# Expert stage of a one-core attention and mixture-of-experts kernel: tiles of 128 rows in place of 256, and a bias sum moved into the attention stage

## The diff under test

- Tiles of 128 rows: NT goes from 35 to 63 (8,960 to 8,064 padded rows). Each step has one gather, one scatter, and two transposes; a first-layer matmul now has 128 moving columns, a second-layer matmul still 256.
- Each of the four pairs of first-layer blocks has its own PSUM bank and its own float32 buffer after Gelu. The transposed rows have two banks, the second-layer results two.
- The high half of the transposed rows is now written by ScalarE; the low half stays on VectorE. Both halves of the inner layer stay on VectorE.
- TensorE's order in a step: second-layer block 0, first-layer blocks 0 and 1, then second- and first-layer blocks in turn.
- The addition of `ln_b` to `X` moves to GpSimd's steps of the attention stage.

```diff
-TS = 256
+TS = 128
 NT = (2 * B * S + E * (TS - 1)) // TS
...
             if split_next:
                 if not isinstance(i, int) or i >= 0:
                     split_context(i + 2, u)
+            if judge:
+                if isinstance(i, int) and i == 4:
+                    pool.wait_ge(loaded["fixed"], 32)
+                pool.wait_ge(n_made, i - 3)
+                nc.gpsimd.tensor_tensor(X[:, i - 4, :], X[:, i - 4, :], ln_b[:], ALU.add).then_inc(shifted, 1)
...
-    xr = sb("xr", [P, 2, SUB, D], F32)
-    xt = sb("xt", [P, 2, 2 * HALVES, TS], F16)
-    g = sb("g", [P, 2, 2 * TS], F32)
...
+    xr = sb("xr", [P, 2, D], F32)
+    xt = sb("xt", [P, 2, 2 * HALVES, P], F16)
+    g = sb("g", [P, FP, 2, P], F32)
...
-    tb = ps("tb", [P, HALVES * TS], F32)
-    hb = [ps(f"hb{k}", [P, 512], F32) for k in range(2)]
-    yb = [[ps(f"yb{u}{s}", [P, 512], F32) for s in range(SUB)] for u in range(2)]
+    tb = [ps(f"tb{u}", [P, 512], F32) for u in range(2)]
+    hb = [ps(f"hb{n}", [P, 512], F32) for n in range(FP)]
+    yb = [ps(f"yb{u}", [P, 512], F32) for u in range(2)]
...
     @block.tensor
+        def widen(f, e, i, u):
+            n = f // 2
+            if f == 0:
+                pe.wait_ge(x_lo, i + 1)
+            if f % 2 == 0:
+                reached(pe, h_gelu[n], i)
+            out = hb[n][:, (f % 2) * P:(f % 2 + 1) * P]
+            cols = slice(f * P, (f + 1) * P)
             for a in range(HALVES):
+                MM(out, w1h[:, e, a, cols], xt[:, u, a, :], start=(a == 0), stop=False)
+                MM(out, w1h[:, e, a, cols], xt[:, u, HALVES + a, :], start=False, stop=False)
+                last = MM(out, w1l[:, e, a, cols], xt[:, u, a, :], start=False, stop=(a == HALVES - 1))
+            if f % 2 == 1:
+                last.then_inc(h_done[n], 1)
+
+        def narrow(f, e, i, u):
+            if f % 2 == 0:
+                pe.wait_ge(h_lo[f // 2], i + 1)
+            if f == 0:
+                reached(pe, y_out, i - 1)
+            out = yb[u][:, 0:D]
+            MM(out, hh[:, u, f, :], w2h[:, e, f, :], start=(f == 0), stop=False)
+            MM(out, hh[:, u, f, :], w2l[:, e, f, :], start=False, stop=False)
+            last = MM(out, hl[:, u, f, :], w2h[:, e, f, :], start=False, stop=(f == FC - 1))
+            if f == FC - 1:
+                last.then_inc(y_done, 1)
...
+            if turn:
+                pe.wait_ge(rows_in[w], by_parity(i + 1, w))
+                reached(pe, x_lo, i)
+                for a in range(HALVES):
+                    last = nc.tensor.transpose(tb[w][:, a * P:(a + 1) * P], xr[:, w, a * P:(a + 1) * P], ident[:])
+                last.then_inc(turned, 1)
             if second:
+                narrow(0, e2, i - 1, w)
+            if first:
+                widen(0, e1, i, u)
+            if first:
+                widen(1, e1, i, u)
+            if second:
+                narrow(1, e2, i - 1, w)
+            if first:
+                widen(2, e1, i, u)
...
     @block.scalar
+        def gelu(n, e, i):
+            act.wait_ge(h_done[n], i + 1)
+            reached(act, h_lo[n], i)
+            for k in range(2):
+                last = nc.scalar.activation(g[:, n, k, :], hb[n][:, k * P:(k + 1) * P], ACT.Gelu,
+                                            bias=b1[:, e, 2 * n + k:2 * n + k + 1], scale=1.0 / WE)
+            last.then_inc(h_gelu[n], 1)
...
+            if first:
+                gelu(1, e1, i)
+            if turn:
+                act.wait_ge(turned, i + 2)
+                reached(act, h_done[FP - 1], i)
+                nc.scalar.copy(xt[:, w, 0:HALVES].rearrange("p q n -> p (q n)"), tb[w][:, 0:HALVES * P]).then_inc(x_hi, 1)
+            if first:
+                gelu(2, e1, i)
...
     @block.vector
+            if load:
+                dve.wait_ge(turned, i + 2)
+                V.tensor_copy(take_now[:, w:w + 1], column(take, i + 3)).then_inc(take_set, 1)
+            if first:
+                dve.wait_ge(h_gelu[0], i + 1)
+                reached(dve, y_done, i - 1)
+                V.tensor_copy(hh[:, u, 0:2, :], g[:, 0]).then_inc(h_hi[0], 1)
+            if first:
+                dve.wait_ge(h_hi[0], i + 1)
+                V.tensor_tensor(hl[:, u, 0:2, :], g[:, 0], hh[:, u, 0:2, :], ALU.subtract).then_inc(h_lo[0], 1)
...
             if turn:
                 dve.wait_ge(x_hi, i + 2)
+                V.tensor_tensor(xt[:, w, HALVES:].rearrange("p q n -> p (q n)"), tb[w][:, 0:HALVES * P],
+                                xt[:, w, 0:HALVES].rearrange("p q n -> p (q n)"), ALU.subtract).then_inc(x_lo, 1)
...
+            if second:
                 dve.wait_ge(put_set, i)
                 dve.wait_ge(y_done, i)
...
+                V.scalar_tensor_tensor(ys[:, w, :], yb[w][:, 0:D], 1.0 / WE, b2[:, e2, :], ALU.mult, ALU.add).then_inc(y_out, 1)
+            if first:
+                dve.wait_ge(h_hi[3], i + 1)
+                V.tensor_tensor(hl[:, u, 6:8, :], g[:, 3], hh[:, u, 6:8, :], ALU.subtract).then_inc(h_lo[3], 1)
```

More of the change, by code:

```diff
@@ L107, in attention_block @@
     bo_all = sb("bo_all", [S, D], F32)
+    ln_b = sb("ln_b", [S, D], F32)
     mask_add = sb("mask_add", [S, T], F32)
@@ L225, in attention_block @@
         "rs_out", "at_out", "att_out", "xb_out", "x2_out", "st_out"))
+    shifted = sem("shifted")
     varied, rooted, refined = sem("varied"), sem("rooted"), sem("refined")
@@ L266, in _ @@
         sp.dma_start(X[:, first:B, :], x_rows[:, first:B, :]).then_inc(loaded["x"], 16)
-        sp.dma_start(keep_all["fixed"][:], t["fixed"]).then_inc(loaded["fixed"], 16)
+        for dst, src in ((keep_all["fixed"][:], t["fixed"]), (ln_b[:], t["ln_b"].to_broadcast([S, D]))):
+            sp.dma_start(dst, src).then_inc(loaded["fixed"], 16)
         def step(i, u, project, find, attend, output, norm, judge, split_next, load_next):
@@ L346, in _ @@
         sp.wait_ge(w_stored, 16 * B)
-        sp.wait_ge(loaded["fixed"], 16)
+        sp.wait_ge(loaded["fixed"], 32)
     @block.gpsimd
@@ L410, in _ @@
         split_steps(pool, step)
+        pool.wait_ge(shifted, B)
     @block.scalar
@@ L1228, in expert_block @@
     w1h, w1l, w2h, w2l = (keep[n] for n in ("w1h", "w1l", "w2h", "w2l"))
-    tile_expert, take, put, X = (keep[n] for n in ("tile_expert", "take", "put", "X"))
-    SUB = TS // P
+    tile_expert, take, put = (keep[n] for n in ("tile_expert", "take", "put"))
+    FP = FC // 2
     ident = sb("ident3f", [P, P], F32)
@@ L1234, in expert_block @@
     b2 = sb("b2", [P, E, D], F32)
-    ln_b = sb("ln_b", [S, D], F32)
-    xr = sb("xr", [P, 2, SUB, D], F32)
-    xt = sb("xt", [P, 2, 2 * HALVES, TS], F16)
-    g = sb("g", [P, 2, 2 * TS], F32)
     warm = sb("warm", [P, 1], F32)
[L1240 to L1244, removed]
-    tb = ps("tb", [P, HALVES * TS], F32)
-    hb = [ps(f"hb{k}", [P, 512], F32) for k in range(2)]
@@ L1258, in expert_block @@
-    y_done, y_out = sem("y_done"), sem("y_out")
-    y_stored = [sem(f"y_stored{u}") for u in range(2)]
-    take_set, put_set = sem("take_set"), sem("put_set")
+    xr = sb("xr", [P, 2, D], F32)
+    xt = sb("xt", [P, 2, 2 * HALVES, P], F16)
+    g = sb("g", [P, FP, 2, P], F32)
+    hh = sb("hh", [P, 2, FC, P], F16)
+    hl = sb("hl", [P, 2, FC, P], F16)
+    ys = sb("ys", [P, 2, D], F32)
+    take_now = sb("take_now", [P, 2], U32)
+    put_now = sb("put_now", [P, 2], U32)
+    tb = [ps(f"tb{u}", [P, 512], F32) for u in range(2)]
@@ new lines, in expert_block @@
+    hb = [ps(f"hb{n}", [P, 512], F32) for n in range(FP)]
+    yb = [ps(f"yb{u}", [P, 512], F32) for u in range(2)]
+    ident_in, loaded = sem("e_ident_in"), sem("e_loaded")
+    take_set, turned, x_hi, x_lo, put_set, y_done, y_out = (sem("e_" + n) for n in (
+        "take_set", "turned", "x_hi", "x_lo", "put_set", "y_done", "y_out"))
+    rows_in, y_stored = ([sem(f"{n}{u}") for u in range(2)] for n in ("rows_in", "y_stored"))
+    h_done, h_gelu, h_hi, h_lo = ([sem(f"{n}{k}") for k in range(FP)] for n in ("h_done", "h_gelu", "h_hi", "h_lo"))
@@ L1262, in expert_block, with column @@
     block = ctx.enter_context(nc.Block())
     def by_parity(b, u):
-        return (b - u) * 8 * SUB + 16 * SUB
-    def blocks(index, i):
-        return index[:, i * SUB:(i + 1) * SUB] if isinstance(i, int) else index[:, bass.ds(i * SUB, SUB)]
+        return (b - u) * 8 + 16
+    def column(index, i):
+        return index[:, i:i + 1] if isinstance(i, int) else index[:, bass.ds(i, 1)]
     @block.sync
@@ L1273, in _ @@
         sp.dma_start(ident[:], t["ident"]).then_inc(ident_in, 16)
-        sp.dma_start(ln_b[:], t["ln_b"].to_broadcast([S, D])).then_inc(loaded, 16)
         sp.dma_start(b1[:], t["b1"]).then_inc(loaded, 16)
@@ L1279, in _ @@
     def _(pool):
-        def counted(i):
-            return i if isinstance(i, int) else pool.to_reg(i)
         def gather(i, u):
-            if not isinstance(i, int) or i >= 2:
-                taken = counted(i)
-                pool.wait_ge(loaded, 48)
-                pool.wait_ge(take_set, taken)
```

(149 more changed lines are left out.)

## What the kernel has to compute

```python
def _L0_ffn_ref(hidden_states, router_w, router_b, w1, b1, w2, b2, ln_w, ln_b):
    ...
    flat = hidden_states.reshape(-1, h)                # 3584 rows of 256
    logits = flat @ router_w.T + router_b
    topk_vals, topk_idx = jax.lax.top_k(logits, TOP_K)   # TOP_K = 2 of 8
    topk_w = jax.nn.softmax(topk_vals, axis=-1)
    out = jnp.zeros_like(flat)
    for e in range(n_exp):
        cw = jnp.sum(jnp.where(topk_idx == e, topk_w, 0.0), axis=-1)
        y = jax.nn.gelu(flat @ w1[e].T + b1[e], approximate=False)   # 256 -> 1024
        y = y @ w2[e].T + b2[e]                                      # 1024 -> 256
        out = out + y * cw[:, None]
    out = out.reshape(b, s, h) + hidden_states
    return _layernorm(out, ln_w, ln_b)
...
x = x + _L0_xattn_ref(_layernorm(x, axis=-1), ctx_1024, ctx_1024, mask_1x1xSxS2_ik0, ...)
x = x + _L0_ffn_ref(_layernorm(x, axis=-1), ...)
```

## The kernel as it stood

| | before |
|---|---|
| median of 3 runs | 1155.74 us (1154.42 to 1156.99) |
| profiled execution, its own time | 1160.04 us |
| span in the trace | 1158.2 us |
| TensorE (PE) busy | 990.8 us, 86% |
| VectorE (DVE) busy | 822.4 us, 71% |
| ScalarE (ACT) busy | 543.5 us, 47% |
| GpSimd (POOL) busy | 436.0 us, 38% |
| mean granted TensorE clock | 0.936 |

### Its profile

The page is one execution under the profiler, slowest core; times in us unless marked ns, Lnnn a source line. Parts: engine busy times, 40 slices in busy tenths (PEclk is TensorE's granted clock), DMA queues, the critical chain, the costliest instruction groups (busy, mean ns, idle before and its releaser), DMA issues. The chain is left out here.

```text
span 1158.2 us, 32890 instructions
## 1 busy us (share of the span) xinstructions
PE 990.8 (86%) x10598; PEld 805.4 (70%) x10599; DVE 822.4 (71%) x2470; ACT 543.5 (47%) x1241; POOL 436.0 (38%) x428
## 2 busy tenths in 40 slices
PE   2599999999999999999983149999999999999271
PEld 1267677777777777777762138888888888888151
DVE  6877677888888888888865945666666666665268
ACT  1256676677677677677652013232323232322142
POOL 4332323433423433433400423444454444442264
PEclk9789999999999999999997569999999999999586
DMA  9645567667667766667623421111111111210794
GB/s 238 160 139 153 161 173 196 174 170 196 181 165 195 192 163 192 187 163 195 176 80 127 176 81 42 42 54 45 45 54 41 50 50 41 54 47 20 162 233 137
DMA packets 131273, 149.17 MB, mean 129 GB/s; under 512 B 37324, under 2 KB 117016, under 8 KB 130072
## 3 DMA queue, kind: packets, MB, share of 16 engines
q1 hardware_dynamic: 124504, 130.18, 41.4%
q0 software_dynamic: 6720, 18.36, 5.2%
HBM read 94.03 MB, written 54.35 MB: 128 GB/s over the span
## 5 line engine op out<-in xcount | busy, mean ns | idle before, releaser
L599 DVE CUSTOM_DVE_ANT_0 sa<-sa,mask_add 112x375 f32<-112x375 f32 x512 | 276.0, 563 | 99.1 <-PE sa L812 97.0
L1404 ACT ACTIVATE g<-hb,b 128x256 f32<-128x256 f32 x280 | 117.6, 471 | 268.7 <-PE hb L1368 268.7
L428 ACT ACTIVATE pt<-sb 125x448 f32<-125x448 f32 x384 | 199.7, 536 | 48.1 <-PE sb L831 47.0
L812 PE MATMUL sa<-stack 96*112 96x375 f16 x512 | 153.7, 331 | 30.7 <-DMA stack<-spill 27.5
L1366 PE MATMUL hb<-xt,w1h 128*128 128x256 f16 x560 | 153.6, 274 | 1.7 <-DVE xt L1427 1.7
L1434 DVE CAST hh<-g 128x512 f16<-128x512 f32 x140 | 66.2, 473 | 123.2 <-ACT g L1404 123.2
L1367 PE MATMUL hb<-xt,w1h 128*128 128x256 f16 x560 | 153.5, 274 | 0.0
L1368 PE MATMUL hb<-xt,w1l 128*128 128x256 f16 x560 | 153.5, 274 | 0.0
L1382 PE MATMUL yb<-w2h,hl 128*128 x560 | 152.6, 273 | 0.0
L1380 PE MATMUL yb<-w2h,hh 128*128 x560 | 152.6, 273 | 0.0
L1381 PE MATMUL yb<-w2l,hh 128*128 x560 | 152.6, 273 | 0.0
(11 more groups left out here) (234 smaller groups left out, 2214.5 us busy)
## 6 DMA issues: line engine op xcount, KB each, us to landing
stack<-spill SPq DMA_DIRECT2D x192, 149.8 KB, 3.1
w_in<-in_w SPq DMA_DIRECT2D x32, 512.0 KB, 4.5
ct<-in_ctxT SPq DMA_DIRECT2D x32, 375.0 KB, 4.5
spill<-kh SPq DMA_DIRECT2D x64, 187.5 KB, 3.7
w_halves<-w_out SPq DMA_DIRECT2D x32, 256.0 KB, 3.0
spill<-qh SPq DMA_DIRECT2D x64, 112.0 KB, 3.8
y<-y SPq DMA_DIRECT2D x16, 448.0 KB, 12.6
spill<-kl SPq DMA_DIRECT2D x32, 187.5 KB, 4.0
```

What stands on the lines that cost most here:

```text
L428: nc.scalar.activation(pt[0:KC, n, :], sbk[n % NS][0:KC, 0:HG * S], ACT.Exp, scale=SCORE_SCALE).then_inc(b_exp[n], 1)
L599: V.tensor_tensor_reduce(sa[h % NA][0:S, 0:T], sa[h % NA][0:S, 0:T], mask_add[:], 1.0, -3.0e38, ALU.add, ALU.max, top[:, u, h:h + 1]).then ...
L812: MM(sa[h % NA][0:S, 0:T], stack[0:96, u, h // 2, T + q:T + q + S], stack[0:96, u, h // 2, 0:T], start=True, stop=True).then_inc(a_scored[ ...
```

## A guess before measuring

The prediction took TensorE's work to bound the expert stage: 1155.7 us, less 32 for the tiles and 4 for filling and draining, plus 1 for the ln_b sums, gave about 1120 us, range 1112 to 1131.

## Measured

The edit cost 9.3% of the run time.

The kernel got slower by 9.3%: 1264.49 us median (1261.81 to 1265.19, 4 runs) against 1156.37 us (1154.42 to 1160.26, 4 runs). The ratio is 1.0926, with a 95% interval of 1.0893 to 1.0959. The profiled execution took 1264.69 us, its span 1262.8 us, 104.6 us more than before.

What follows compares the result with a forecast made beforehand.

Steps and rivals of the forecast that it cites:

- 0.05 us for the loop and the register loads: Expert stage, per tile: allowance for loop and register loads on TensorE, raising 5.55 us to 5.6 us.
- the sum per tile: Expert stage: TensorE's matmuls and transposes 5.55 us, with loop and register loads 5.6 us; 63 tiles make 353 us, against 385.
- The array's time: Expert stage, TensorE per tile: second-layer matmuls 2.64 us, first-layer 2.69 us, transposes 0.22 us, together 5.55 us.
- The loads of weights stayed hidden: Expert stage, first layer: weight loads should stay hidden behind 128-column matmuls, at 0.056 us each.
- the other engines would fit: Expert stage: VectorE should still fit, with an estimated 4.2 us of work in a tile of 5.6 us.
- Filling and draining the pipeline: Ends of the expert stage: half as large a tile should give 4 us more gain.
- cost of the bias sums in attention: Attention stage, ln_b sums moved to a mostly waiting GpSimd: cost put at 0 to 2 us.
- The rival in the prediction: Expert stage: five-engine waits paid 63 times stretch a tile to 6.5 us, kernel about 1177 us; chance of slower 0.04.

## Looking back

### Why the prediction was wrong

**The main cause.** The prediction said 1120 us and the kernel took 1264.49 us, because the prediction took the array of TensorE, which does the matmuls, for the only limit inside the engine. TensorE also has an instruction stream. For each tile that stream loads the expert number twice and computes 24 weight addresses in registers, whether the tile has 128 or 256 rows. With both taken out of TensorE's stream, and every matmul, transfer and semaphore wait left in, the changed kernel took 1108.98 us and a tile 5.52 us; with them it takes 7.97 us.

**The step that failed** is the term "0.05 us for the loop and the register loads" in the sum per tile, which had no source. For the address arithmetic the sum had nothing. Loads and arithmetic together measured 7.97 - 5.52 = 2.45 us, and over 63 tiles that is 154 us. A term of this size fits what the kernel before leaves exposed (its holes at the transposes were 0 and about 0.17 us in turn), not what the work takes. With the register work taken out of the kernel before, its time did not change (ratio 1.0019, interval 0.9986 to 1.0053) and a tile took 10.92 us in place of 11.03: all but 0.11 us was hidden. A hidden cost shows its size only in its own records, and these stood in the trace before the change:

```profile
L1342 PEldq TENSOR_LOAD <-tile_expert x35: 296/302/495, 681.2 to 1054.3; - x35
```

One such load is 0.302 us, with 0.151 us of register work behind it, twice a tile; the 24 address computations are 46 + 32 ns each, 1.87 us together. That is some 2.8 us, to which the stream's time for the matmuls and the loads of weights comes. An estimate of that from the trace after: three short matmuls with 0.078 us of arithmetic step 0.235 us, which leaves 0.052 us for each matmul with its load of weights, or 3.9 us for 74. The sum of 6.7 us is above the array's 5.55 us a tile.

**How the cost comes about.** Where short matmuls follow one another, the start times step 0.235 us from one group of three to the next (838.34, 838.58, 838.81 us) where the array needs 0.168 us. Where two such groups alternate with one of the second layer, the three take 0.74 us and the array needs 0.66. The stream, with 0.078 us of register work in every group, is the slower of the two. With the loads taken away and the arithmetic kept, a tile takes 6.51 us, still more than the array's 5.52 us. So the stream never gets ahead, and when the loads come, almost nothing is queued for the array:

```profile
852.16 0.27 PE L1343 MATMUL yb<-w2h,hl 128*128 x1
...
L1350 PEldq TENSOR_LOAD <-tile_expert x1: 300/300/300, 852.2 to 852.2; - x1
...
853.59 0.41 PE L1357 MATMUL tb<-ident3f,xr 128*128 128x128 f32 x2 [1.16 <-issue]
```

The tile's last matmul starts at 852.16 us, its first load at 852.2, and the array is idle for 1.16 us before the transposes. The loads cost 1.46 us a tile, nearly all of it such idle time of TensorE. With the loads alone, and constant addresses, the stream does get ahead: a tile takes 6.07 us, so the same loads cost 0.55 us. That is why 0.99 us (the arithmetic alone) and 0.55 us (the loads alone) make 2.45 us together. At 256 rows a matmul takes 0.109 us in place of 0.056 us, and the stream leads by about 2 us when it comes to the loads: one tile's first load starts at 856.4 us, and the array still works without a gap until the transposes at 858.27 us. That covers two loads. Four loads more in each tile there cost 91 us, 2.6 us a tile. What bounds the lead, a queue with so many places or something else, was not tested.

The Trainium skill, "Advanced Engine Details and Errata", section "Sequencer Loop", says that a control instruction runs in the sequencer's own code while other engine instructions can be read and queued. The runs show only part of this: matmuls queued ahead of the loads ran on while these were executed, but with six loads a tile in the kernel before TensorE then stood idle for 2.0 or 2.6 us before the transposes, which come behind the loads in its program. The Trainium skill, "DMA: Bandwidth & Descriptors", section "Latency and other measured facts", gives a floor of about 0.6 us for a `tensor_load`; the records here show 0.30 us for the load itself, and with the register work behind it one load follows another every 0.65 us in the run with six loads a tile.

**What was right.** The array's time was right: 5.55 us a tile was forecast from the matmuls of 112 columns in attention, and 5.52 us is what the tile takes once the stream is out of the way. The loads of weights stayed hidden behind 128 columns; matmuls started 0.056 us apart in that run. That the other engines would fit was right too: VectorE was forecast at 4.2 us of a tile, and it is 64.58 us in 100 us of 5.52 us tiles, 3.6 us. Filling and draining the pipeline gained more than the 4 us forecast: without loads and arithmetic the span was 51 us shorter than before, and the tiles (35 of 11.03 us, 63 of 5.52) make only 38 of them. That run took 1108.98 us, so with nothing to pay for the stream the forecast of 1120 us would have been some 10 us too long. No cost of the bias sums in attention shows, although GpSimd spends 39 us more there: the first expert gather starts at 673.9 us after and 674.4 us before, and in the other traces at 668.5 to 673.5 us with the sums moved and at 679.3 and 684.9 us without. The spread of these is too wide to tell 0 from 2 us.

**The rival in the prediction** named a slower tile (6.5 us, 1177 us), but by waits among five engines. The direction was that of the measured outcome and the mechanism was not: with all these waits kept and the register work gone, TensorE was busy 100.00 us in 100. The chance of 0.04 for slower was too low, as one of TensorE's two limits had not been looked at.

**The rest of the change.** With the expert stage of before and only its tile set to 128 rows the kernel took 1264.02 us in one run, as long as with the whole change. The new banks and buffers could hardly help: in that run too the waits view of TensorE from 700 to 1000 us lists nothing but 48.0 us of "issue" before the transposes (51.2 us with the whole change).

Open: whether a kernel that keeps the routed expert and loads its number once per tile, early enough, would come near 1109 us was not tried. The run without loads but with the arithmetic took 1169.82 us, beside 1159.9 us for the kernel before on the same chip, so taking away the loads alone would not have made the kernel faster.

### What to carry to other kernels

Before a loop body is made shorter, count what its engine's instruction stream does once per turn (value loads, address arithmetic from a register, branch) in the stream's own records, and set that sum against the new body: work that was hidden behind 11 us a tile was the limit at 5.5 us. A small hole at a loop's edge is what is left of a cost, not its size. A change that halves the work per turn and doubles the turns can be tested in one run by making the dynamic address a constant: if the time falls to the array's sum, the stream was the limit.

### What the runs showed of the hardware that was not expected

- A tile can run half of its matmuls at a lower granted clock without being longer, when the stream is the limit. The tile from 830.00 to 837.64 us took 7.64 us, as others did (7.57 to 7.64 us), though the granted clock was 0.62 in its first part, most of it at the lower level of 1.2 GHz. TensorE had been idle for 1.73 us before it, but so it had for 1.78 us before the tile from 814.14 us, whose clock stayed at 1.00. The hole behind this tile was 0.18 us in place of 1.1. The windows view of this tile:

```profile
829.90:834.29 4.39, 4.29 (x35) 3.66 (x36) 1.56 (x5) 0.62 (x2) 1.96 (x2) 0.62 0.16 55
834.29:837.60 3.31, 3.17 (x41) 2.74 (x39) 1.74 (x5) 1.85 (x7) 0.00 (x0) 0.99 0.02 6
```

  It does not hold everywhere: in the run with the expert stage of before and tiles of 128 rows the tile from 840.78 us, with a clock of 0.61 in its first half, took 8.38 us, where those from 825.00 and 873.80 us, at a clock of 1.00, took 7.56 and 7.60 us.

- The loads of one scalar for TensorE cost 0.73 us each where exposed (half of 1.46), of which 0.30 us is the load; two of them are hidden behind matmuls of 256 columns and most of the next four is not.
- TensorE's busy time of 83.49 us in 100 did not mean that another engine held it: what it waited for was its own stream, which the waits view charges to "issue".
